# Hot-only rounds ahead of the shared ones, 176 columns scattered, and the dense matrix wiped by GpSimd

## The chip, the cores and the metric

The kernel runs on one core of a Trainium2 chip, as one program that holds two graph layers, two mixture-of-experts layers and all that lies between them. The metric is the device time of that core in microseconds, lower is better. A core has five engines with queues of their own, which meet only at semaphores: TensorE (PE in the profile, its weight loads PEld), VectorE (DVE), ScalarE (ACT), GpSimd (POOL) and SyncE (SP).

## The reference

The input is `x`, 3125 nodes of 256 features, and a list of 50,000 edges (`src`, `dst`, `edge_weight`). A node's `dst` is drawn as 3125 times the square of a uniform number, so nearly half of the edges end in the first 750 nodes. The part that this case is about is the layer norm, the product with `W` and the weighted sum over the edges:

```python
def _L0_gnn_ref(x, W, bias, edge_row, edge_col, edge_val):
    h = x @ W
    msgs = h[edge_col] * edge_val[:, None]
    agg = jax.ops.segment_sum(msgs, edge_row, num_segments=N_NODES)
    return agg + bias
...
def _L1_gnn_ref(x, edge_index, edge_weight, W_in, b_in, ...):
    row, col = (edge_index[0], edge_index[1])
    h = x @ W_in + b_in
    for l in range(N_LAYERS):
        msgs = edge_weight[:, None] * h[col]
        pooled = jax.ops.segment_sum(msgs, row, num_segments=N_NODES) + h
        ...
```

In the kernel a node's sum goes by its `src`, and what is gathered for an edge is the row of its `dst`. Two mixture-of-experts layers follow, one behind each graph layer. They and the second graph layer's three aggregations stay as they were.

## The kernel before

The change lies in the first 724 us, in two stages. `P` is 125 partitions, `NT` 25 blocks of 125 nodes, `SLOT` 128 edges to a tile.

**`stage_prepare`** sorts the edges. Each of the 125 partitions holds 400 edges (`EJ`, the columns). An edge's bucket (`EB`, 75 of them) is the block of its node and whether its gathered row is among the first 750 (`HOT`): bucket 0 to 24 hold the cold edges, 25 to 74 the hot ones in two groups. Every bucket is padded to pairs of tiles. The loop over the buckets in the VectorE block (line 678 on) takes each edge's place from products in PSUM. Then the edges are brought to their places by two ways that run side by side:

- The first `SCATTERED` = 192 columns go through memory: SyncE copies 16 columns at a time into `pay_st` and `idx_st` (lines 564, 565), GpSimd issues one indirect DMA per column (line 612, 192 in all). When all have landed SyncE reads the table back into `slots` (line 569).
- The other 208 columns (`PERMUTED`) go by products: class `Permute`. VectorE makes three one-hots to a column (lines 424, 426, 427), ScalarE three weighted copies (line 440), TensorE eight products that sum up in PSUM (line 453). VectorE then copies the sum out (line 431) and unpacks it (lines 470 to 472), and `merge` adds it to `slots` (lines 477 to 479), once the read-back has landed.

The sort lends space from the large matrix `A_hot` (`hot_room`), for its one-hots. So this space must be zero again before the next stage: 7,280 columns by ScalarE (line 779), 7,720 by VectorE (line 700). At the end of VectorE's block stand the owners (lines 702 to 710: for each pair of tiles the block of nodes it belongs to, from `ps_own`) and the lists (lines 713 to 723: where the hot tiles begin, how many rounds of each kind there are).

A stage is a block: all engines meet behind it, then the next begins.

**`stage_aggregate_nodes`** works in rounds of 16 tiles. A cold round gathers 16 times 128 rows by indirect DMAs on GpSimd (line 849), VectorE makes a one-hot for each tile (line 888), TensorE multiplies (line 874) and VectorE adds to `X` (line 907). A hot round gathers nothing. ScalarE makes `hot_targets` (lines 982 and 986, an absolute value and a relu), VectorE `hot_sources` (line 999), TensorE multiplies (line 1009), and VectorE adds to `A_hot` (line 1023). The ring of targets holds eight tiles, four pairs. The order of the rounds is written out by hand for each engine: first `both`, the smaller of the two counts, in which a quarter of a cold round (four tiles) takes turns with a quarter of a hot one (two pairs), then the cold rounds that are left, then the hot ones. GpSimd gathers a quarter when ScalarE has copied its indices (`stage`, lines 822 and 823) and the products of the same quarter of the round before are done. ScalarE stages quarter q of round i in quarter q of that round. The counts are known only on the chip, so each loop runs to the largest count that any input could need, in spans of four (`SPAN`), and skips by branches what is not there. The hot part of the result is then multiplied in the next block (lines 1130 to 1141).

## Time and profile before

| | us |
|---|---|
| median of 3 runs | 2835.36 (2832.05 to 2838.21) |
| the profiled execution | 2835.26 |
| its span | 2833.2 |
| PE busy | 2291.4 (81%) |
| POOL busy | 1280.9 (45%) |
| DVE busy | 1275.6 (45%) |
| ACT busy | 932.4 (33%) |

The profiled execution's own time stands beside the median of the runs, and its span is 2 us shorter than its time. The busy times say which engine works most over the whole, and not which wait ends last in a stage; that takes the stages one at a time. The chain of work that ended last covers the final mixture layer alone (22% of the span), and reaches nothing of the two stages that are changed. They have a barrier behind each, so what a stage takes is passed on to the end.

### The profile page before, as it was taken

Reading aid. Unit: us, or ns where it says so; the run is one execution under the profiler, and the core shown is the slowest. Engines: PE = TensorE matmul, PEld = TensorE weight load, DVE = VectorE, ACT = ScalarE, POOL = GpSimd, SP = SyncE. Lnnn points to the kernel's source line nnn. Section 1 sums busy time; section 2 is a strip of 40 time slices with the busy share of each in tenths; the row PEclk is TensorE's granted clock in tenths of the full one; section 3 lists DMA queues with packets and bytes.
Section 4 is the critical chain, followed back from the end, with each engine's and each line's share of the span. In section 5 each row is a group of like instructions: output and inputs, shape, how many; then the busy total and the mean of one; then the engine's idle time right before and its main releaser. Section 6 shows DMA issues by size and latency. Waiting matters only on the chain. (4 is left out here: it accounts for less than half of the span.)

```text
span 2833.2 us, 51817 instructions
## 1 busy us (share of the span) xinstructions
PE 2291.4 (81%) x13799; PEld 2043.2 (72%) x13799; DVE 1275.6 (45%) x3682; ACT 932.4 (33%) x2740; POOL 1280.9 (45%) x1341
## 2 busy tenths in 40 slices
PE   6999558887858966887567786668776899999999
PEld 4899548887757834777546776467763899999988
DVE  8899657776353343433343433434434521111121
ACT  5799557776011233000030000300003323333322
POOL 1477757773002452777507777067771011111041
PEclk9999779999967978999788998889987699999999
DMA  3100033332036943333314334033331379999822
GB/s 83 39 3 3 3 96 96 100 102 51 1 83 198 350 145 106 105 105 105 80 50 112 104 105 101 34 108 105 105 104 17 109 254 329 327 326 325 292 82 61
DMA packets 239350, 347.35 MB, mean 123 GB/s; under 512 B 56495, under 2 KB 188544, under 8 KB 238848
## 3 DMA queue, kind: packets, MB, share of 16 engines
q1 hardware_dynamic: 175886, 195.84, 21.4%
q0 software_dynamic: 60096, 146.86, 19.1%
q10 hardware_dynamic: 3250, 3.20, 0.4%
q8 instruction: 60, 0.98, 0.1%
q14 instruction: 58, 0.48, 0.1%
HBM read 306.68 MB, written 38.62 MB: 122 GB/s over the span
## 5 line engine op out<-in xcount | busy, mean ns | idle before, releaser
L849 POOL DMA_INDIRECT z_or_messages<-h_rows,agg_idx x672 | 639.0, 951 | 317.4 <-issue 190.4
L880 PE MATMUL ps<-z_or_messages 128*128 128x125 f32 x2688 | 384.1, 304 | 188.5 <-DMA z_or_messages<-h_rows,agg_idx 140.7
L880 PEld LDWEIGHTS ps<-z_or_messages 128*128 128x128 f32 x2688 | 363.0, 215 | 211.1 <-issue 146.6
L1520 POOL DMA_INDIRECT moe_room<-h_rows,moe_inverse x112 | 105.9, 946 | 554.4 <-PE ps L1610 390.6
L822 ACT CAST agg_idx<-slots 128x4 int32 x232 | 45.0, 194 | 839.2 <-PE ps L880 492.2
L907 DVE TENSOR_TENSOR h_features<-h_features,ps 128x250 f32 x336 | 139.0, 414 | 395.0 <-PE ps L880 332.3
L1779 ACT ACTIVATE moe_room<-ps,moe_b 128x128 f32<-128x128 f32 x560 | 163.1, 368 | 361.7 <-PE ps L1622 361.7
L1622 PE MATMUL ps<-moe_room 128*128 128x128 f32 x2240 | 273.0, 277 | 3.4 <-DVE moe_room L1831 1.8
L1622 PEld LDWEIGHTS ps<-moe_room 128*128 128x128 f32 x2240 | 260.0, 192 | 10.8 <-issue 4.6
L612 POOL DMA_INDIRECT payloads<-pay_st,idx_st x192 | 202.2, 1053 | 141.8 <-DMA idx_st<-slot_i 86.9
L1634 PE MATMUL ps<-moe_room 128*128 128x256 f32 x1120 | 260.8, 380 | 2.3 <-ACT moe_room L1779 1.7
L849 POOL DMA_INDIRECT agg_room<-h_rows,agg_idx x224 | 213.7, 954 | 97.4 <-issue 66.3
L1634 PEld LDWEIGHTS ps<-moe_room 128*128 128x128 f32 x1120 | 204.3, 190 | 27.0 <-issue 2.0
L888 DVE TENSOR_SCALAR z_or_messages<-col,agg_key 128x125 f32<-128x125 f32 x696 | 211.3, 362 | 26.6 <-ACT agg_key L823 26.6
L453 PE MATMUL ps<-perm_tile,perm_weighted 125*128 125x280 f32 x1664 | 214.8, 291 | 2.2 <-ACT perm_weighted L440 2.2
L453 PEld LDWEIGHTS ps<-perm_tile,perm_weighted 125*128 125x128 f32 x1664 | 214.6, 188 | 2.6 <-ACT perm_weighted L440 2.6
L440 ACT ACTIVATE perm_weighted<-permute_room 125x128 fp32r<-125x128 f32 x624 | 202.1, 392 | 12.0 <-DVE permute_room L424 2.8
L874 PE MATMUL ps<-agg_room 128*125 128x256 f32 x448 | 116.3, 405 | 96.2 <-DMA agg_room<-h_rows,agg_idx 95.6
L1009 PEld LDWEIGHTS ps<-hot_sources,hot_targets 128*125 128x125 f32 x1536 | 179.7, 191 | 16.3 <-issue 9.1
L1009 PE MATMUL ps<-hot_sources,hot_targets 128*125 128x125 f32 x1536 | 180.9, 275 | 11.4 <-issue 9.0
L1840 DVE TENSOR_TENSOR moe_room<-ps,moe_b 128x256 f32<-128x256 f32 x56 | 23.8, 425 | 351.2 <-PE ps L1634 351.2
L874 PEld LDWEIGHTS ps<-agg_room 128*125 128x125 f32 x448 | 83.2, 196 | 115.9 <-issue 98.2
(317 smaller groups left out, 3556.1 us busy)
## 6 DMA issues: line engine op xcount, KB each, us to landing
moe_room<-in_L_ffn_W1p_dram SPq DMA_DIRECT2D x56, 1024.0 KB, 6.4
moe_room<-in_L_ffn_W2p_dram SPq DMA_DIRECT2D x56, 1024.0 KB, 7.0
moe_room<-in_L_ffn_w_dram SPq DMA_DIRECT2D x112, 256.0 KB, 4.9
expert_out<-moe_room SPq DMA_DIRECT2D x112, 128.0 KB, 5.4
z_or_messages<-h_rows,agg_idx POOLq DMA_INDIRECT x672, 2.8
h_rows<-moe_xn SPq DMA_DIRECT2D x10, 625.0 KB
h_rows<-layer_rows SPq DMA_DIRECT2D x48, 128.0 KB, 1.7
agg_room<-h_rows,agg_idx POOLq DMA_INDIRECT x224
```

Source lines behind the costliest of these rows:

```text
L440: last = self.pg.nc.scalar.activation(self.weighted[:, u, x, :], self.place[:, u, :], ACT.Copy, scale=self.parts[:, bass.ds(i * long + c, ...
L453: last = nc.tensor.matmul(self.ps[:, x // 2, h, :], self.weighted[:, u, x, :], self.tile[:, u, h * (FILLED // 2):(h + 1) * (FILLED // 2)], ...
L612: g.indirect_dma_start(pg.pay_dram, bass.IndirectOffsetOnAxis(ap=idx_st[:, h, k:k + 1], axis=0), pay_st[:, h, k, :], None).then_inc(scat[8 ...
L849: self.pg.nc.gpsimd.indirect_dma_start(self.G[:, k, :], None, self.pg.H, bass.IndirectOffsetOnAxis(ap=self.idx[:, k:k + 1], axis=0)).then_ ...
L874: last = nc.tensor.matmul(out, self.S[:, k, :], self.G[:, k, :], start=(u == 0), stop=(u == PAIR - 1))
L880: last = nc.tensor.matmul(out[:, c, :], self.G[:, k, c * 128:(c + 1) * 128], self.S[:, k, :], start=(u == 0), stop=(u == PAIR - 1))
L888: self.pg.nc.vector.tensor_scalar(self.S[:, k, :], self.pg.col[:, 0:P], self.key[:, k, 0:1], self.key[:, k, 1:2], ALU.is_equal, ALU.mult). ...
L907: nc.vector.tensor_tensor(a, a, p, ALU.add).then_inc(self.s_acc, 1)
L1009: last = nc.tensor.matmul(block_psum(h)[:, d, :], T[:, k, d * P:(d + 1) * P], S[:, k, :], start=(u == 0), stop=(u == PAIR - 1))
L1622: last = nc.tensor.matmul(self.fc1_psum(t, f), w[:, k, f * 128:(f + 1) * 128], self.xt[:, t % self.RT, k, :], start=(k == 0), stop=(k == K ...
L1634: last = nc.tensor.matmul(ps[:, 6 + t % 2, 0:D], self.hid[:, t % self.RH, f, :], w[:, f, :], start=(f == 0), stop=(f == FK - 1))
L1779: last = a.activation(self.hid[:, t % self.RH, f, :], self.fc1_psum(t, f), ACT.Gelu, bias=self.b1_sb[:, bass.ds(e, 1), f])
```

## The change

It has five parts.

1. `SCATTERED` is 176 instead of 192, so `PERMUTED` is 224 instead of 208.
2. The space lent from `A_hot` (15,000 columns of fp32) is wiped by one memset on GpSimd behind its last scatter. The two wipes of ScalarE (line 779) and VectorE (line 700) go.
3. The owners of the hot pairs come from a second product beside `ps_own`, with weights (`hop`) in place of ones, and three VectorE instructions in place of eight. Two more products to TensorE, three small instructions near VectorE's start.
4. The lists are worked out inside the loop over the buckets, ahead of bucket 30, with one more count: `EXTRA`, the hot rounds that have no cold one beside them.
5. In `stage_aggregate_nodes` the hot-only rounds run first, then the shared ones, then the cold-only ones. Every loop is skipped as a whole where its count is reached already. ScalarE stages three quarters of the first cold round ahead of everything, and the later ones three quarters of a round earlier than before.

The diff, cut to what matters:

```diff
-FIRST, COLD, HOTTER, BOTH, ANY, PAIRS_FIRST = range(6)
-SCATTERED = 192
+FIRST, COLD, HOTTER, BOTH, EXTRA, PAIRS_FIRST = range(6)
+SCATTERED = 176
...
+LISTS_AT = 30
...
-        ps_own = pg.ps[:, 7, 0:EDGE_PAIRS]
+        ps_own, ps_hot = pg.ps[:, 7, 0:EDGE_PAIRS], pg.ps[0:1, 6, 0:EDGE_PAIRS]
...
-                pool.wait_ge(s_zero, 1)
+                pool.wait_ge(s_took, EB)
+                g.memset(hot_room[:, 0:lent], 0.0).then_inc(s_zero, 1)
+                pool.wait_ge(s_zero, 2)
...
+                for s, (first, n) in enumerate(SETS):
+                    at = hop[:, s:s + 1]
+                    step(v.tensor_scalar(at, pg.ident[0:SET, NT:NT + 1], -2.0 * N, float(P), ALU.mult, ALU.add))
+                    if s:
+                        step(v.scalar_tensor_tensor(at, pg.ident[0:SET, 0:1], -2.0 * N, at, ALU.mult, ALU.add))
...
+                    if b == LISTS_AT:
+                        list_at, end = buf["start"][0:1, NT:NT + 1], buf["start"][0:1, EB:EB + 1]
+                        step(v.tensor_copy(pg.lists[:, FIRST:FIRST + 1], list_at))
+                        step(v.tensor_scalar(pg.lists[:, PAIRS_FIRST:PAIRS_FIRST + 1], list_at, 1.0 / PAIR, None, ALU.mult))
+                        step(v.tensor_scalar(pg.lists[:, COLD:COLD + 1], list_at, 1.0 / ROUND, None, ALU.mult))
+                        step(v.tensor_tensor(row1[:, 0:1], end, list_at, ALU.subtract))
+                        step(v.tensor_scalar(rounds_at[:], pg.tiles[:, 0:HOT_ROUNDS], float(HR // PAIR), row1[:, 0:1],
+                                             ALU.mult, ALU.is_lt))
+                        step(v.tensor_reduce(row1[:, 1:2], rounds_at[:], AXIS.X, ALU.add))
+                        step(v.tensor_copy(pg.lists[:, HOTTER:HOTTER + 1], row1[:, 1:2]))
+                        step(v.tensor_copy(row1[:, 2:3], pg.lists[:, COLD:COLD + 1]))
+                        step(v.tensor_tensor(pg.lists[:, BOTH:BOTH + 1], row1[:, 1:2], row1[:, 2:3], ALU.min))
+                        step(v.tensor_copy(row1[:, 3:4], pg.lists[:, BOTH:BOTH + 1]))
+                        step(v.tensor_tensor(pg.lists[:, EXTRA:EXTRA + 1], row1[:, 1:2], row1[:, 3:4], ALU.subtract))
...
-                step(v.memset(hot_room[:, part * zeros:lent], 0.0))
                 dve.wait_ge(s_own, 1)
-                step(v.tensor_scalar(owner[:], ps_own[0:1, :], -1.0, None, ALU.add))
-                step(v.tensor_scalar(pg.owner_n[:], owner[:], float(P), None, ALU.mult))
-                step(v.tensor_copy(pg.owner_t[:], owner[:]))
-                step(v.tensor_scalar(ahead[:], owner[:], float(NT), None, ALU.is_ge))
-                for c in range(2, GROUPS + 1):
-                    step(v.scalar_tensor_tensor(ahead[:], owner[:], float(c * NT), ahead[:], ALU.is_ge, ALU.add))
-                step(v.tensor_scalar(ahead[:], ahead[:], -2.0 * N, float(GROUPS * N), ALU.mult, ALU.add))
-                step(v.scalar_tensor_tensor(ahead[:], owner[:], float(P), ahead[:], ALU.mult, ALU.add))
-                step(v.tensor_scalar(pg.owner_h[:], ahead[:], float(GROUPS * N - P), None, ALU.min))
-
-                first, end = buf["start"][0:1, NT:NT + 1], buf["start"][0:1, EB:EB + 1]
...
-                step(v.tensor_tensor(pg.lists[:, ANY:ANY + 1], row1[:, 1:2], row1[:, 2:3], ALU.max))
+                step(v.tensor_scalar(pg.owner_t[:], ps_own[0:1, :], -1.0, None, ALU.add))
+                step(v.tensor_scalar(pg.owner_n[:], ps_own[0:1, :], float(P), -float(P), ALU.mult, ALU.add))
+                step(v.tensor_scalar(pg.owner_h[:], ps_hot, float(GROUPS * N - P), None, ALU.add))
...
-                    last = nc.tensor.matmul(ps_own, pg.ones[0:n, :], later[0:n, s, :], start=(s == 0),
+                    nc.tensor.matmul(ps_own, pg.ones[0:n, :], later[0:n, s, :], start=(s == 0),
+                                     stop=(s == len(SETS) - 1))
+                    last = nc.tensor.matmul(ps_hot, hop[0:n, s:s + 1], later[0:n, s, :], start=(s == 0),
...
-                act.wait_ge(s_took, EB)
-                nc.scalar.copy(hot_room[:, 0:part * zeros].rearrange("p (a c) -> p a c", c=zeros),
-                               zero[0:P, :].unsqueeze(1).to_broadcast([P, part, zeros])).then_inc(s_wiped, 1)
                 norm.stored(act)
-                act.wait_ge(s_wiped, 2)
+                act.wait_ge(s_wiped, 1)
...
-            with eng.Fori(0, -(-limit // SPAN)) as o:
-                with eng.If(count > first + o * SPAN):
-                    with eng.Fori(0, SPAN) as s:
-                        i = first + (o * SPAN + s)
-                        with eng.If(count > i):
-                            body(i)
+            with eng.If(count > first):
+                with eng.Fori(0, -(-limit // SPAN)) as o:
+                    with eng.If(count > first + o * SPAN):
+                        with eng.Fori(0, SPAN) as s:
+                            i = first + (o * SPAN + s)
+                            with eng.If(count > i):
+                                body(i)
...
-                n, m, first, both = (agg.rounds(act, k) for k in (COLD, HOTTER, FIRST, BOTH))
+                n, extra, first, both = (agg.rounds(act, k) for k in (COLD, EXTRA, FIRST, BOTH))
                 act.sem_inc(s_dst, by_act(HR))
+                for q in range(3):
+                    agg.stage(act, 0, q)
                 stage_hot(act, first, 0, 0)
+
+                def stage_ahead(i, q):
+                    agg.stage(act, i + 1 if q else i, q - 1 if q else 3)
 
                 def both_lists(i):
                     for q in range(4):
-                        agg.stage(act, i, q)
+                        stage_ahead(i, q)
                         for h in range(q * EACH, (q + 1) * EACH):
-                            targets(act, first, i, h)
+                            targets(act, first, i + extra, h)
+
+                def cold_list(i):
+                    for q in range(4):
+                        stage_ahead(i, q)
 
                 def hot_list(i):
                     for h in range(HP):
                         targets(act, first, i, h)
 
+                rounds(act, extra, 0, HOT_ROUNDS, hot_list)
                 rounds(act, both, 0, BOTH_ROUNDS, both_lists)
-                rounds(act, n + 1, both, COLD_ROUNDS + 1, lambda i: agg.stage_round(act, n, i))
-                rounds(act, m, both, HOT_ROUNDS, hot_list)
+                rounds(act, n, both, COLD_ROUNDS, cold_list)
...
-                            hot_product(pe, i, h)
+                            hot_product(pe, i + extra, h)
...
+                rounds(pe, extra, 0, HOT_ROUNDS, hot_list)
                 rounds(pe, both, 0, BOTH_ROUNDS, both_lists)
                 rounds(pe, n, both, COLD_ROUNDS, cold_list)
-                rounds(pe, m, both, HOT_ROUNDS, hot_list)
...
+                rounds(dve, extra, 0, HOT_ROUNDS, hot_list)
                 rounds(dve, both, 0, BOTH_ROUNDS, both_lists)
                 rounds(dve, n, both, COLD_ROUNDS, cold_list)
-                rounds(dve, m, both, HOT_ROUNDS, hot_list)
```

GpSimd's queue at the end of `stage_prepare`, behind the loop of scatters; before:

```order
L607 REGISTER_ALU
L607 COMPARE_AND_BRANCH
L130 UNCONDITIONAL_BRANCH [waits slots_zeroed]
L1052 UNCONDITIONAL_BRANCH [waits barrier_Pool_Activation_PE_DVE_SP_gather]
L140 ISA
```

and in the change:

```order
L607 REGISTER_ALU
L607 COMPARE_AND_BRANCH
L616 MEMSET A_hot 125x15000 [waits ranks_taken]
L131 UNCONDITIONAL_BRANCH [waits slots_zeroed]
L1062 UNCONDITIONAL_BRANCH [waits barrier_Pool_Activation_PE_DVE_SP_gather]
L141 ISA
```

The memset stands between the last scatter and the barrier, and the barrier waits for it.

VectorE's queue at the end of the same stage, from the unpacking (`perm_got_i`) to the first addition of `merge`; before, where 19 instructions stand between:

```order
L472 TENSOR_SCALAR perm_got_i<-perm_got_i 128x560 [waits sort_chain]
L700 MEMSET A_hot 125x7720 [waits sort_chain]
L702 TENSOR_SCALAR owner<-ps 1x296 [waits owners,sort_chain]
L703 TENSOR_SCALAR owner_n<-owner 1x296 [waits sort_chain]
...
L723 TENSOR_TENSOR lists<-row 1x1 [waits sort_chain]
L477 TENSOR_TENSOR slots<-slots,permute_room 128x560 [waits payload_back,sort_chain]
```

and in the change, where three are left, all of them with their input in PSUM:

```order
L472 TENSOR_SCALAR perm_got_i<-perm_got_i 128x560 [waits sort_chain]
L473 TENSOR_SCALAR perm_got_i<-perm_got_i 128x560 [waits sort_chain]
L722 TENSOR_SCALAR owner_t<-ps 1x296 [waits owners,sort_chain]
L723 TENSOR_SCALAR owner_n<-ps 1x296 [waits sort_chain]
L724 TENSOR_SCALAR owner_h<-ps 1x296 [waits sort_chain]
L478 TENSOR_TENSOR slots<-slots,permute_room 128x560 [waits payload_back,sort_chain]
```

The wipe and the lists are gone from between them, and `merge` stands right behind the owners.

ScalarE's queue at the start of `stage_aggregate_nodes` (`agg_idx` and `agg_key` are a quarter of a cold round, `hot_key` the keys of eight hot tiles); before:

```order
L973 ISA [waits hot_targets,hot_sources]
L973 COPY hot_key<-slots 128x8x2
L974 ISA
L974 ACTIVATE hot_key<-slots 128x8
L951 UNCONDITIONAL_BRANCH
...
L822 ISA [waits agg0_hot]
L822 COPY agg_idx<-slots 128x4
L823 ISA
L823 COPY agg_key<-slots 128x8
```

and in the change:

```order
L822 CAST agg_idx<-slots 128x4 [waits agg0_hot,agg0_mm]
L823 COPY agg_key<-slots 128x8
...
L974 ISA [waits hot_targets,hot_sources]
L974 COPY hot_key<-slots 128x8x2
L975 ISA
L975 ACTIVATE hot_key<-slots 128x8
L951 COMPARE_AND_BRANCH
```

The pair of `agg_idx` and `agg_key` stands there three times ahead of the first hot key, and behind the loop's start come targets of hot tiles alone.

## Rows read from the trace of the kernel before

**Rows 1.** Busy, 99 to 319 us: length, PE, PEld, DVE, ACT, POOL, clock, DMA
```profile
99.00:319.00 220.00, 217.57 (x1668) 215.29 (x1667) 202.75 (x624) 206.08 (x636) 170.93 (x160) 1.00 0.05 7
```

**Rows 2.** Timeline, end of the sort: start, us, engine, what, [idle before <-releaser]
```profile
318.70 0.96 POOL L612 DMA_INDIRECT payloads<-pay_st,idx_st  x1 [0.30 <-issue]
...
359.11 0.95 POOL L612 DMA_INDIRECT payloads<-pay_st,idx_st  x1 [0.31 <-issue]
361.30 0.36 SPq L569 DMA_DIRECT2D slots<-payloads  x1
366.51 1.14 DVE L477 TENSOR_TENSOR slots<-slots,permute_room 128x560 f32<-128x560 f32 x1 [28.28 <-DMA slots<-payloads]
...
370.53 0.28 SPq L1154 DMA_DIRECT2D hot_rows<-h_rows  x1
```

**Rows 3.** Timeline, the permutation's first products, and VectorE behind it
```profile
106.99 2.22 PE L453 MATMUL ps<-perm_tile,perm_weighted 125*128 125x280 f32 x15 [2.19 <-ACT perm_weighted L440]
...
321.88 1.32 DVE L431 COPY permute_room<-ps 128x1120 f32<-128x1120 f32 x1 [2.92 <-PE ps L453]
...
324.27 0.69 DVE L472 TENSOR_SCALAR perm_got_i<-perm_got_i 128x560 int32<-128x560 int32 x1
...
333.17 0.45 DVE L702 TENSOR_SCALAR owner<-ps 1x296 f32<-1x296 f32 x1
```

**Rows 4.** Timeline, a memset on GpSimd in a later stage, and VectorE beside it
```profile
1445.97 5.31 POOL L2105 MEMSET h_features<- 128x6250 f32 x1 [47.79 <-PE ps L2024]
...
1447.62 3.68 DVE L2048 TENSOR_SCALAR layer_std<-layer_mv 128x2 f32<-128x2 f32 x1
1451.57 0.17 DVE L2051 RECIPROCAL layer_std<-layer_std 128x2 f32<-128x2 f32 x1 [0.27 <-ACT layer_std L2058]
```

**Rows 5.** Timeline, VectorE at bucket 30, and TensorE at the owners' products
```profile
59.76 1.58 DVE L683 COPY_PREDICATED ranks<-A_hot,ps 125x400 f32<-125x400 uint16 x3 [0.54 <-PE ps L749]
...
91.04 1.42 PE L761 MATMUL ps<-column_counts,ones 50*128 50x296 f32 x4
```

**Rows 6.** Timeline, start of the aggregation: first key, first gather, first product
```profile
373.39 0.21 ACT L973 COPY hot_key<-slots 128x16 f32 x1 [47.94 <-DVEq L812]
...
375.44 1.07 POOL L849 DMA_INDIRECT agg_room<-h_rows,agg_idx  x1 [15.38 <-ACT agg_key L823]
...
382.46 3.56 PE L874 MATMUL ps<-agg_room 128*125 128x256 f32 x8 [60.62 <-DMA agg_room<-h_rows,agg_idx]
```

**Rows 7.** Groups of the aggregation (371 to 724 us): busy, mean ns, idle before, releasers
```profile
L849 POOL DMA_INDIRECT agg_room<-h_rows,agg_idx x224 | 213.7, 954 | 97.4 <-issue 66.3 <-ACT agg_key L823 26.8 <-PE ps L874 4.3
L1009 PE MATMUL ps<-hot_sources,hot_targets 128*125 128x125 f32 x1536 | 180.9, 275 | 11.4 <-issue 9.0 <-ACT hot_targets L986 2.4
...
L874 PE MATMUL ps<-agg_room 128*125 128x256 f32 x448 | 116.3, 405 | 96.2 <-DMA agg_room<-h_rows,agg_idx 95.6 <-DVE X L907 0.2 <-DVE agg_room L888 0.2
```

**Rows 8.** Timeline, one quarter of a shared round on TensorE
```profile
543.27 1.99 PE L874 MATMUL ps<-agg_room 128*125 128x256 f32 x8 [0.51 <-DMA agg_room<-h_rows,agg_idx]
545.09 2.78 PE L1009 MATMUL ps<-hot_sources,hot_targets 128*125 128x125 f32 x24
```

**Rows 9.** Timeline, from the last gather to the next block
```profile
670.29 0.94 POOL L849 DMA_INDIRECT agg_room<-h_rows,agg_idx  x1 [0.31 <-issue]
...
677.54 2.78 PE L1009 MATMUL ps<-hot_sources,hot_targets 128*125 128x125 f32 x24
...
678.89 1.11 ACT L982 ACTIVATE hot_targets<-hot_col,hot_key 128x375 f32<-128x375 f32 x2 [6.03 <-issue]
...
699.68 1.11 ACT L982 ACTIVATE hot_targets<-hot_col,hot_key 128x375 f32<-128x375 f32 x2
...
707.03 1.09 ACT L982 ACTIVATE hot_targets<-hot_col,hot_key 128x375 f32<-128x375 f32 x2
...
717.44 0.34 DVE L999 TENSOR_SCALAR hot_sources<-col,hot_key 128x125 f32<-128x125 f32 x1
...
724.15 0.42 DVE L1138 TENSOR_TENSOR X<-X,bias_l 125x256 f32<-125x256 f32 x1 [6.38 <-PEq L130]
```

23 lines of the change are left out of this document (6 added, 17 removed).

## The prediction

> **What bounds the kernel now.** I read the busy times by stretch first, then the timeline of each engine where the change acts, because a barrier stands behind each stage and only the wait that ends last in a stage counts.
>
> The sort has two ways side by side, and they are not even. Between 99 and 319 us TensorE is busy for 217.6 of 220 us with the permutation, and GpSimd has issued 160 of its 192 scatters [rows 1]. The permutation's sum is copied out at 321.9, but the last scatter is issued at 359.1, the read-back starts at 361.3, `merge` at 366.5 after VectorE has idled 28.3 us for it, and the next block's first transfer is at 370.5 [rows 2, 3]. So the scatters set the end, then the read-back and `merge`: 370.5 - 360.1 = 10.5 us behind the last scatter. Each scatter takes 0.95 to 1.2 us plus 0.3 us of issue. The pace is 1.37 us beside the permutation (220 / 160) and 1.26 behind it ((359.11 - 318.70) / 32).
>
> The aggregation has 1536 hot and 448 cold matmul records [rows 7]. A hot round has 96 (8 pairs, 3 blocks, 2 tiles, 2 records each), a cold one 32, so there are 16 hot and 14 cold rounds: 14 shared, 2 hot-only, and `EXTRA` is 2. In the shared part GpSimd is the limit: 224 gathers of 0.95 + 0.30 = 1.25 us are 280.6 us, and from first to end they take 671.2 - 375.4 = 295.8 [rows 6, 9], so 15.2 us are stalls, most of them for ScalarE's keys (26.8 us less the 15.4 ahead of the first gather [rows 6, 7]). TensorE needs 1.82 + 2.78 = 4.6 us to a quarter, GpSimd 5.0 [rows 8]. Behind the last gather come 9.1 us of products, 9.0 us in which TensorE walks through empty loops, and 27 us of hot-only rounds with GpSimd idle, up to 716.3; the next block starts at 724.15 [rows 7, 9].
>
> **The sort, step by step.** *The start.* Three instructions on one column near VectorE's start, about 0.19 us each with their gap (0.17 for the small one in [rows 4]), stand on the chain: +0.6. The eleven for the lists ahead of bucket 30 take 2 us, but VectorE idles there 0.54 us for TensorE in every three buckets [rows 5], and four banks of prefixes lie between: I take +0.3. The scatters so start 0.9 later, less 0.1 for shorter columns: +0.8. The permutation starts behind the owners' products, which double: 1.42 us become 2.8 [rows 5], and ScalarE's norm waits for TensorE. So it starts 0.9 + 1.3 = 2.2 later, bounded by 0.9 (hidden) and 2.3.
>
> *The scatters.* 16 fewer. The permutation takes (321.88 - 106.99) / 208 = 1.033 us a column [rows 3], so 16 more are 16.5 us, and VectorE's loop goes on until 319 + 16.5 + 2.2 = 337.7. By then nearly all scatters are at the slow pace. The last of 176 started at 338.9 before (359.11 - 16 x 1.263); 14 or 15 of them lose 0.11, and with the start that is 338.9 + 1.6 + 0.8 = 341.3, ended at 342.2.
>
> *The wipe.* The memset of 6250 columns takes 5.31 us [rows 4], 0.85 ns a column, so 15,000 take 12.6. It can be issued from 342.5 on.
>
> *VectorE beside it.* Its copy of the sum starts at 321.9 + 16.5 + 2.2 = 340.6 and the three unpacking instructions run from 341.9 to 343.6 [rows 3]. They have one input in SBUF and their output there. In [rows 4] such an instruction on two columns, TENSOR_SCALAR of line 2048, takes 3.68 us and ends at 1451.30, which is when GpSimd's memset ends (1445.97 + 5.31 = 1451.28). A small one behind it takes 0.17. So it was held until the memset was done. Here the memset comes in the middle of the three: I take that it starts between two of them, at 342.9, ends at 355.5, and holds the last until then. Behind it: 0.5 for that instruction, three owners at up to 0.45 with gaps (1.5), `merge` 3.5 (366.51 to 370.03), barrier 0.5 [rows 2, 3]. The block ends at 361.5. The read-back is long there (341.9 + 0.8 + 0.5 + 5.2 is 348.4). Gain 370.5 - 361.5 = **9.0**. Without the hold the wipe itself ends last, at 355.5 to 356.2, and the gain is 14.
>
> The Trainium skill, SBUF — State Buffer, § Who interferes with whom, has the pair of ports that VectorE and GpSimd share as an exclusive lock: whoever starts first keeps it for the whole instruction. The trace agrees (3.68 us). The same section says that a VectorE instruction with two inputs in SBUF is held only by a GpSimd instruction that reads SBUF, and a memset only writes. By that `merge` may run beside the wipe, as rival 1 below has it; if it were held too, that rival would give some 2796 instead of 2793.
>
> VectorE's own wipe (6.5 us), ScalarE's (6.3) and the long list of small instructions go, but they lay in the 28.3 us of idle time: nothing. Of that cover about 3 us are left between owners and read-back.
>
> **The aggregation, step by step**, from the block's start (370.5 before). Before: 353.6 us to 724.15.
>
> *Hot-only rounds.* ScalarE's first key comes at +2.9 [rows 6]. Three stages (0.35 each) go ahead of the hot key: hot targets start at +4.7. Four pairs take 707.03 - 699.68 = 7.35 us on ScalarE [rows 9], 16 pairs 29.4: +34.1, TensorE's last product at +36. GpSimd gathers three quarters of the first cold round meanwhile, and the hot-only rounds hide that.
>
> *The walk.* Before, TensorE passed 12 empty turns (2 in the span, 3 and 7 whole spans) in 9.0 us, 0.75 each; ScalarE 10 in 6.03, 0.60 each [rows 9]. Between hot-only and shared rounds there are now 2 + 7 = 9: TensorE 6.7, ready at +42.7; ScalarE 5.4, at +39.5. The first cold product behind an idle time takes 3.56 us for 8 records, against 1.99 later on [rows 6, 8]: done at +46.2. ScalarE then stages the next round's first quarter: GpSimd goes on at +46.9.
>
> By the Trainium skill, Advanced Engine Details and Errata, § Control Flow Timing, a turn with two compares and three jumps would be an estimated 0.37 us, and the walk 3 us shorter. The rows have 0.60 and 0.75, and those stand in the sum.
>
> *Shared rounds.* 13 x 16 = 208 gathers at 1.2525 are 260.5, and 3 for stalls, since a quarter's keys are now staged as soon as its buffer is free: +310.4. Bounds: 0, and 15.2 as before. Products behind: 9.1, VectorE 1.5 more, then 6.4 less 4 empty turns (5 instead of 9, 2.4): **+325.0**. Gain 353.6 - 325.0 = **28.6**.
>
> *What else this moves.* A stage of ScalarE now waits for the cold product of the quarter before, and the targets of two hot pairs queue behind it. They need 0.4 + 2.1 + 2.0 = 4.5 us and TensorE comes to the second pair 1.6 + 2.8 + 1.6 = 6.0 us behind that product, so it doesn't wait. VectorE's work in a quarter is about 4.7 us, under GpSimd's 5.0. The later 2109 us are the same instructions with the same data: nothing.
>
> Sum: 2835.26 - 9.0 - 28.6 = 2797.7 for the profiled execution, which is 0.1 us off the median of the runs. I say 2797.5.
>
> **The rivals.**
> 1. *The unpacking is done before the wipe starts* (the leaving of the scatter loop costs 1 us, or the permutation's start is not delayed). Then the hold falls away. For: a gap of 0.6 us decides, and VectorE's own copy of the sum starts only 1.9 us before the memset can. Against: the doubled products delay it. 2835.3 - 14 - 28.6 = 2793.
> 2. *The gathers stall as before.* VectorE is near its limit, and if it is late with one-hots the keys are too. For: stalls were scattered over all rounds. Against: most are put down to ScalarE's keys [rows 7], which now come earlier. 12 us more: 2810.
> 3. *Slower: ScalarE and TensorE in turns.* If each quarter's cold product, stage, targets and hot products follow one another, a quarter takes 2.0 + 0.4 + 4.1 + 1.4 = 7.9 us instead of 5.0, 162 us over 56 quarters: 2960. It decides for slower from 37.6 / 56 = 0.67 above 5.0, at 5.7 us a quarter. Against: the slack of 1.5 us above.
>
> That the change doesn't do what it says would need `EXTRA` = 0, and the counts [rows 7] give 2.
>
> **How the numbers follow.** Forecast 0.50, no hold 0.28, stalls as before 0.17, slower 0.05. Forecast and no hold have in common the uncertainty of the walk, of the slow first product and of the stalls, some 5 us either way. The range from 2787 to 2811 takes in the no-hold case with the walk a few us shorter, and the stalls as before. A measurement of this kernel can tell 0.2% (5.7 us) from no change. Faster 0.94, same 0.01, slower 0.05.
>
> **What would show it.** In the profile after: the last scatter at 341 and the wipe of 12.6 us behind it; one of the three unpacking instructions with some 12 us that ends with the wipe, or none (rival 1); the next block at 361 or 356. In the aggregation: hot products from 7 us after the block's start, GpSimd waiting about 25 us for the fourth quarter's keys and then 1.25 us a gather without gaps (gaps over 10 us in sum are rival 2), TensorE's quarters at 5.0 us (5.7 or more is rival 3), and the next block 325 us after this one. A permutation that ends later than the read-back, or a time in the later stages that differs by over 3 us, would make the sum wrong in ways I have not priced.

## The result, and the profile after

| | before | after |
|---|---|---|
| median of the runs, us | 2836.78 (2832.05 to 2840.47, 4 runs) | 2801.53 (2799.85 to 2802.67, 4 runs) |
| profiled execution, us | 2835.26, span 2833.2 | 2800.41, span 2798.3 |
| start of the aggregation's block | 370.53 | 361.81 |
| start of the block behind it | 724.15 | 687.05 |

The ratio is 0.9876, 95% interval 0.9859 to 0.9893: 34.9 us less by the profiled executions, where the sum had 37.6. By the block starts the sort gave 8.7 us (forecast 9.0) and the aggregation 353.6 - 325.2 = 28.4 us (forecast 28.6); the later stages took 2.2 us back. So both terms came out within 0.3 us. The experiments show that one of them, the sort's, did so by luck.

The timeline at the end of the sort, after; it answers to [rows 2] and [rows 3]. Columns: start, length in us, engine, line, operation, and in brackets the idle time before it and what ended that.

```profile
340.05 0.96 POOL L612 DMA_INDIRECT payloads<-pay_st,idx_st  x1 [0.30 <-issue]
340.95 1.32 DVE L432 COPY permute_room<-ps 128x1120 f32<-128x1120 f32 x1 [3.04 <-PE ps L454]
341.01 12.62 POOL L616 MEMSET A_hot<- 125x15000 f32 x1
342.24 0.36 SPq L569 DMA_DIRECT2D slots<-payloads  x1
342.31 11.62 DVE L471 CAST perm_got_i<-permute_room 128x560 int32<-128x560 f32 x1
353.97 0.45 DVE L472 TENSOR_SCALAR perm_got_i<-perm_got_i 128x560 int32<-128x560 int32 x1
...
355.92 0.45 DVE L724 TENSOR_SCALAR owner_h<-ps 1x296 int32<-1x296 f32 x1
356.40 1.15 DVE L478 TENSOR_TENSOR slots<-slots,permute_room 128x560 f32<-128x560 f32 x1
...
358.77 1.15 DVE L480 TENSOR_TENSOR slots<-slots,perm_got_i 128x560 f32<-128x560 f32 x1
361.81 0.28 SPq L1164 DMA_DIRECT2D hot_rows<-h_rows  x1
```

The wipe starts in the moment in which the last scatter is done. VectorE's first unpacking instruction, a cast of 0.45 us by the lines behind it, takes 11.62 us and ends 0.3 us behind the memset. Then comes everything that the prediction had behind the hold, up to the end of `merge` at 359.92. But the next block starts at 361.81, 1.9 us later. Before the change that gap was 0.5 us (370.03 to 370.53, [rows 2]). Nothing in this timeline fills it; it is the first thing to ask about.

The timeline of the aggregation, after: its first key and first gather (against [rows 6]), the change from hot-only to shared rounds, and the end (against [rows 9]).

```profile
364.83 0.20 ACT L822 CAST agg_idx<-slots 128x4 int32<-128x4 f32 x1 [26.47 <-DVEq L1096]
...
366.04 0.61 ACT L983 ACTIVATE hot_targets<-hot_col,hot_key 128x375 f32<-128x375 f32 x1 [0.30 <-ACT hot_key L975]
366.08 1.06 POOL L849 DMA_INDIRECT agg_room<-h_rows,agg_idx  x1 [12.45 <-ACT agg_key L823]
...
401.22 0.20 ACT L822 CAST agg_idx<-slots 128x4 int32 x1 [5.61 <-issue]
...
402.37 0.94 POOL L849 DMA_INDIRECT agg_room<-h_rows,agg_idx  x1 [21.24 <-ACT agg_key L823]
...
404.00 3.77 PE L874 MATMUL ps<-agg_room 128*125 128x256 f32 x8 [6.59 <-issue]
...
409.15 0.94 POOL L849 DMA_INDIRECT agg_room<-h_rows,agg_idx  x1 [2.08 <-ACT agg_key L823]
...
670.64 0.95 POOL L849 DMA_INDIRECT agg_room<-h_rows,agg_idx  x1 [0.30 <-issue]
...
683.30 0.34 DVE L1000 TENSOR_SCALAR hot_sources<-col,hot_key 128x125 f32<-128x125 f32 x1
...
687.05 0.43 DVE L1148 TENSOR_TENSOR X<-X,bias_l 125x256 f32<-125x256 f32 x1 [3.41 <-PEq L131]
```

Its groups, 355 to 690 us; these answer to [rows 7]:

```profile
L849 POOL DMA_INDIRECT agg_room<-h_rows,agg_idx x224 | 214.9, 959 | 103.1 <-issue 64.6 <-ACT agg_key L823 38.5
L1010 PE MATMUL ps<-hot_sources,hot_targets 128*125 128x125 f32 x1536 | 183.3, 276 | 36.2 <-ACT hot_targets L987 32.5 <-DVE hot_sources L1000 3.8
...
L874 PE MATMUL ps<-agg_room 128*125 128x256 f32 x448 | 110.9, 391 | 21.2 <-DMA agg_room<-h_rows,agg_idx 8.9 <-issue 6.7 <-DVE agg_room L888 4.7
```

The gathers and products are as many and about as long as before. GpSimd waits more for ScalarE's keys (38.5 us against 26.8 in [rows 7]), yet 12.45 us of that lie ahead of the first gather and reach back into the sort, and 21.24 us lie under the hot-only rounds. That leaves 4.8 us. Of TensorE's 95.6 us of waiting for gathered rows before [rows 7], 60.6 lay ahead of its first product and reached back into the sort [rows 6]; the 35.0 within the rounds fall to 8.9. Its new idle time for hot targets must be read in the same way: of the 32.5 us, 27.3 lie ahead of the first hot product at 368.19 and reach back into the sort, 4.0 lie in the hot-only rounds, in which ScalarE works without a gap, and 1.1 behind them.

### The profile page after: what moved, and what is told of

Its sections match the earlier page's. It is cut to its first block and busy times, and to the rows that moved or that the text cites. A ratio compares the mean times of both kernels' runs of the same rounds, so it can differ in the third digit from the quotient of the medians.

```text
span 2798.3 us, 52461 instructions
## 1 busy us (share of the span) xinstructions
PE 2300.4 (82%) x13931; PEld 2049.3 (73%) x13931; DVE 1296.8 (46%) x3728; ACT 938.1 (34%) x2789; POOL 1280.2 (46%) x1326
## 5 line engine op out<-in xcount | busy, mean ns | idle before, releaser
L822 ACT CAST agg_idx<-slots 128x4 int32 (+1 forms) x233 | 45.7, 196 | 916.0 <-PE ps L880 445.6
L1789 ACT ACTIVATE moe_room<-ps,moe_b 128x128 f32<-128x128 f32 x560 | 163.2, 368 | 364.6 <-PE ps L1632 364.4
L612 POOL DMA_INDIRECT payloads<-pay_st,idx_st x176 | 188.6, 1072 | 136.6 <-DMA idx_st<-slot_i 85.1
L454 PE MATMUL ps<-perm_tile,perm_weighted 125*128 125x280 f32 x1792 | 231.4, 291 | 2.1 <-ACT perm_weighted L441 2.1
L454 PEld LDWEIGHTS ps<-perm_tile,perm_weighted 125*128 125x128 f32 x1792 | 231.1, 188 | 2.5 <-ACT perm_weighted L441 2.5
L441 ACT ACTIVATE perm_weighted<-permute_room 125x128 fp32r<-125x128 f32 x672 | 213.1, 391 | 17.4 <-DVE permute_room L425 16.0
L1010 PE MATMUL ps<-hot_sources,hot_targets 128*125 128x125 f32 x1536 | 183.3, 276 | 36.2 <-ACT hot_targets L987 32.5
L1010 PEld LDWEIGHTS ps<-hot_sources,hot_targets 128*125 128x125 f32 x1536 | 177.6, 190 | 47.3 <-ACT hot_targets L987 42.5
L1188 PE MATMUL ps<-z_or_places,gnn_w 128*128 (+1 forms) x312 | 92.1, 426 | 46.8 <-DMA agg_hot_rows<-h_rows 46.8
```

The source lines that it names most:

```text
L441: last = self.pg.nc.scalar.activation(self.weighted[:, u, x, :], self.place[:, u, :], ACT.Copy, scale=self.parts[:, bass.ds(i * long + c, ...
L454: last = nc.tensor.matmul(self.ps[:, x // 2, h, :], self.weighted[:, u, x, :], self.tile[:, u, h * (FILLED // 2):(h + 1) * (FILLED // 2)], ...
L612: g.indirect_dma_start(pg.pay_dram, bass.IndirectOffsetOnAxis(ap=idx_st[:, h, k:k + 1], axis=0), pay_st[:, h, k, :], None).then_inc(scat[8 ...
L1010: last = nc.tensor.matmul(block_psum(h)[:, d, :], T[:, k, d * P:(d + 1) * P], S[:, k, :], start=(u == 0), stop=(u == PAIR - 1))
L1789: last = a.activation(self.hid[:, t % self.RH, f, :], self.fc1_psum(t, f), ACT.Gelu, bias=self.b1_sb[:, bass.ds(e, 1), f])
```

## The experiments

My theory after the comparison: the two parts of the gain add; the keys staged ahead take the stalls away, the order takes the tail away; and at the sort's end the memset holds VectorE. Open was what fills 1.9 us behind `merge`.

### The halves apart

`sort_only` is the sort of the changed kernel with the aggregation of the kernel before, the whole function, of which this is the core on ScalarE:

```diff
-                rounds(act, extra, 0, HOT_ROUNDS, hot_list)
                 rounds(act, both, 0, BOTH_ROUNDS, both_lists)
-                rounds(act, n, both, COLD_ROUNDS, cold_list)
+                rounds(act, n + 1, both, COLD_ROUNDS + 1, lambda i: agg.stage_round(act, n, i))
+                rounds(act, m, both, HOT_ROUNDS, hot_list)
```

> The sort of the changed kernel (176 columns scattered, weighted owners, the wipe by GpSimd) with the aggregation of the kernel before, hot-only rounds last. Theory (the two gains add): the aggregation's block starts at 361.8, as in the changed kernel, 8.7 us earlier than the 370.5 of before, it then takes the 353.6 us of before, and the whole is 8 to 9 us faster than before: about 2827. Rival (the halves depend on each other, as through the place at which the lists are written or buffers that come free sooner): another length of the aggregation, by more than 1.5 us, and a gain outside 7 to 10 us.

`rounds_only` is the reverse, the sort of before with the changed aggregation, and with the one number that this needs more:

```diff
-                step(v.tensor_tensor(pg.lists[:, ANY:ANY + 1], row1[:, 1:2], row1[:, 2:3], ALU.max))
+                step(v.tensor_copy(row1[:, 3:4], pg.lists[:, BOTH:BOTH + 1]))
+                step(v.tensor_tensor(pg.lists[:, EXTRA:EXTRA + 1], row1[:, 1:2], row1[:, 3:4], ALU.subtract))
```

> The sort of the kernel before with the aggregation of the changed kernel (hot-only rounds first, three stages of keys ahead); the one more number that it needs, the count of hot-only rounds, is worked out among the others on VectorE. Theory: block start at 370.5 as before, block of 325.2 us as in the changed kernel instead of 353.6; some 2 us of it are lost in the later stages, as in the changed kernel: 26 to 28 us faster than before, about 2808. Rival (the loss of 2 us in the later stages belongs to the changed sort, since the data then lies otherwise in memory): here no loss, 28.4 us, and the time between the aggregation's end and the end of the kernel equals that of before.

Measured, the landmarks of each profiled execution (start of the aggregation's block, start of the next block, their difference, and from there to the end of the span):

| kernel | block at | next block at | aggregation | rest | ratio to before |
|---|---|---|---|---|---|
| before | 370.53 | 724.15 | 353.6 | 2109.0 | |
| after | 361.81 | 687.05 | 325.2 | 2111.2 | 0.9876 (0.9859 to 0.9893) |
| sort_only | 360.88 | 717.35 | 356.5 | 2111.6 | 0.9957 (0.9944 to 0.9971) |
| rounds_only | 370.58 | 696.99 | 326.4 | 2115.8 | 0.9900 (0.9874 to 0.9925) |

Each part taken in its own stage, the gains add: the block starts say 9.7 us for the sort and 27.2 for the aggregation, together 36.9 against 37.1 in the changed kernel. The ratios, 0.43% and 1.00%, agree with its 1.24% within their intervals. But what I had named as the sign of the rival is there in `sort_only`: its aggregation takes 2.9 us more than before, and its gain is outside 7 to 10 us, 12 by the ratio (8 to 16) and 6.8 by the start of the block behind the aggregation. 2.3 of the 2.9 us are stalls between its gathers (17.8 us against 15.5 in the kernel before, counted as below). In the ten traces whose aggregation is the changed kernel's the stage varies only from 325.0 to 326.9 us. Whether the sort reaches into the old aggregation or its stalls vary by themselves stays open.

The block start itself is good to 1 us. `sort_only` has the changed kernel's sort, and starts the next block 0.9 us sooner: its last scatter ended at 340.08 and not at 341.01, and the permutation's sum was copied out at 342.30 and not at 340.95. Of the ten traces in which this sort is the same up to there, seven are like `sort_only` in both and three like the changed kernel. What decides between the two isn't shown.

The rival on the loss in the later stages falls: the rest is no shorter in `rounds_only`. Over all 14 profiled executions of this study it lies between 2106.8 and 2118.4 us, and most of that is one stage, the first mixture of experts behind the hot products (324.9 to 333.2 us from GpSimd's first instruction in it to the next stage's first gather). The 2.2 us that the changed kernel lost there lie inside that spread, and prove nothing.

### Does the memset hold VectorE, and is that what ends the block?

`wipe_waits` sets the memset behind the unpacking:

```diff
                 pool.wait_ge(s_took, EB)
+                pool.wait_ge(s_unpacked, 1)
                 g.memset(hot_room[:, 0:lent], 0.0).then_inc(s_zero, 1)
...
                 perm.unpack(step)
+                dve.sem_inc(s_unpacked, 1)
```

> The changed kernel, with GpSimd's memset of 15,000 columns waiting until VectorE has done its three unpacking instructions (one more semaphore). Theory (the memset holds VectorE's SBUF-to-SBUF copies and nothing else was late): the copy that took 11.62 us takes 0.45, the unpacking is done by 343.8, the memset runs from about 344 to 356.6, the owners' instructions (from PSUM) run beside it. If merge, with two inputs in SBUF, isn't held by a memset either, it runs at 348 to 352 and the memset ends last: next block at 358 to 358.5, 3.5 us faster than the changed kernel, about 2798. If merge is held as the copy was: it starts behind the memset at 356.6, next block at 361.8, the same time as the changed kernel. Rival (VectorE was late for another reason, such as the permutation's sum): the copy stays long though no memset runs.

Its timeline:

```profile
343.74 0.45 DVE L471 CAST perm_got_i<-permute_room 128x560 int32<-128x560 f32 x1
...
345.34 12.60 POOL L617 MEMSET A_hot<- 125x15000 f32 x1 [5.19 <-DVEq L722]
...
346.78 1.16 DVE L478 TENSOR_TENSOR slots<-slots,permute_room 128x560 f32<-128x560 f32 x1
...
349.17 1.17 DVE L480 TENSOR_TENSOR slots<-slots,perm_got_i 128x560 f32<-128x560 f32 x1
366.13 0.28 SPq L1166 DMA_DIRECT2D hot_rows<-h_rows  x1
```

The hold is shown: the cast takes 0.45 us. `merge`, whose instructions have two inputs in SBUF, runs beside the memset in 1.16 us each, against 1.15 without one. The Trainium skill, SBUF — State Buffer, § Who interferes with whom, has a two-input VectorE instruction held only by a GpSimd instruction that reads SBUF. A memset only writes, and the trace agrees.

And yet the block ends 4.3 us later than in the changed kernel, 15.8 us behind `merge`, and the median, 2807.95 us, lies above the changed kernel's, with a ratio of 0.9898 (0.9871 to 0.9924; the intervals overlap). The copy is as expected, but every time of the next block that I had written down is wrong. The number that explains it stands in three traces: from the end of the memset to the next block it is 366.13 - 357.94 = 8.19 here, 361.81 - 353.63 = 8.18 in the changed kernel and 360.88 - 352.70 = 8.18 in `sort_only`. So GpSimd's end, not VectorE's, ended the sort.

`wipe_scalar` has no memset on GpSimd:

```diff
-                pool.wait_ge(s_took, EB)
-                g.memset(hot_room[:, 0:lent], 0.0).then_inc(s_zero, 1)
-                pool.wait_ge(s_zero, 2)
+                pool.wait_ge(s_zero, 1)
...
+                act.wait_ge(s_took, EB)
+                nc.scalar.copy(hot_room[:, 0:lent].rearrange("p (a c) -> p a c", c=250),
+                               zero[0:P, 0:250].unsqueeze(1).to_broadcast([P, lent // 250, 250])).then_inc(s_wiped, 1)
                 norm.stored(act)
-                act.wait_ge(s_wiped, 1)
+                act.wait_ge(s_wiped, 2)
```

> The changed kernel, with the whole wipe of 15,000 columns on ScalarE, as soon as the last bucket is taken, and none on GpSimd. Theory (GpSimd's memset held VectorE): ScalarE needs about 12.9 us (6.3 us for its half before) from 338.5 to 351.5 and holds nobody; VectorE unpacks at 342 to 343.7, the owners end at 345.5, merge follows the read-back at 347.5 to 351; the next block starts at 352 to 353, 9 to 10 us faster than the changed kernel, about 2792. Rival 1 (ScalarE's wipe ends last because it starts later, behind its products for the norm): block at 354 to 356. Rival 2 (any engine's writes into this room hold VectorE): a copy of some 10 us is still there and the time is that of the changed kernel.

```profile
339.43 12.69 ACT L780 COPY A_hot<-zero 125x15000 f32<-125x15000 f32 x1
...
343.47 0.45 DVE L471 CAST perm_got_i<-permute_room 128x560 int32<-128x560 f32 x1
...
348.84 1.20 DVE L480 TENSOR_TENSOR slots<-slots,perm_got_i 128x560 f32<-128x560 f32 x1
352.64 0.28 SPq L1165 DMA_DIRECT2D hot_rows<-h_rows  x1
```

As expected: nobody is held, the block starts 0.5 us behind ScalarE's wipe, 9.2 us earlier than in the changed kernel. Median 2794.59 us, ratio 0.9845 (0.9821 to 0.9870). Both the hold and GpSimd's late end had to go for this: without the hold alone `wipe_waits` got nothing, and without the 8.2 us alone `merge` would, by an estimate from the changed kernel's rows, have ended the block at 359.92 + 0.5 = 360.4, 1.4 us earlier.

### What are the 8.2 us?

Three kernels, each with a single execution. `half_memset` halves the memset and leaves 7,500 columns unwiped:

```diff
-                g.memset(hot_room[:, 0:lent], 0.0).then_inc(s_zero, 1)
+                g.memset(hot_room[:, 0:lent // 2], 0.0).then_inc(s_zero, 1)
```

> The changed kernel, with GpSimd's memset on the first 7,500 of the 15,000 columns only; the other half isn't wiped, so a part of the dense matrix is wrong. What is open: the next block starts 8.18 us behind the memset's recorded end in the changed kernel, in sort_only and in wipe_waits, though merge is done sooner. Theory F (a fixed time that GpSimd needs between its last instruction and the end of its block): memset from 341.0 to 347.3, VectorE's copy held until 347.6, merge done at 353.6, and the block at 347.3 + 8.2 = 355.5. Theory P (the memset lasts longer than recorded, 20.8 us for 15,000 columns): 10.4 us from 341.0 are 351.4, merge ends last at 353.6, block at 354.1. Theory H (my prediction's: the hold and merge end last and the barrier behind merge took 1.9 instead of 0.5): block at 354.1 to 355.5, so this run alone doesn't tell it from the others; the two beside it do.

```profile
340.05 6.38 POOL L616 MEMSET A_hot<- 125x7500 f32 x1
...
343.64 3.10 DVE L471 CAST perm_got_i<-permute_room 128x560 int32<-128x560 f32 x1
...
351.57 1.15 DVE L480 TENSOR_TENSOR slots<-slots,perm_got_i 128x560 f32<-128x560 f32 x1
354.62 0.28 SPq L1164 DMA_DIRECT2D hot_rows<-h_rows  x1
```

346.43 + 8.19 = 354.62, with `merge` done at 352.72: a fixed time (theory F), not a share of the memset. The hold again ends 0.3 us behind the memset.

`pool_waits` is `wipe_scalar` with GpSimd waiting and doing nothing:

```diff
                 pool.wait_ge(s_zero, 1)
+                pool.wait_ge(s_wiped, 2)
```

> wipe_scalar (the wipe on ScalarE, block start at 352.6), with GpSimd waiting at the end of its block until ScalarE's wipe is done at 352.1, and issuing nothing. Theory F1 (any late arrival of GpSimd at the block's end costs 8.2 us): next block at 352.1 + 8.2 = 360.3, 7.7 us slower than wipe_scalar. Theory F2 or P (the 8.2 us belong to an instruction of GpSimd, to its write-out or to a length that the record doesn't show): a wait adds nothing, block at 352.6 to 352.9.

```profile
339.57 12.69 ACT L781 COPY A_hot<-zero 125x15000 f32<-125x15000 f32 x1
...
360.51 0.28 SPq L1166 DMA_DIRECT2D hot_rows<-h_rows  x1
```

`pool_tiny` is `wipe_scalar` with a memset of 250 columns behind the same wait:

```diff
-                pool.wait_ge(s_zero, 1)
+                pool.wait_ge(s_wiped, 2)
+                g.memset(hot_room[:, 0:250], 0.0).then_inc(s_zero, 1)
+                pool.wait_ge(s_zero, 2)
```

> wipe_scalar, with GpSimd waiting until ScalarE's wipe is done at 352.1 and then wiping 250 of the columns again (0.2 us). Theory F1 or F2 (8.2 us fixed): block at 352.1 + 0.2 + 8.2 = 360.6. Theory P (in proportion to the memset): 352.8 to 353.2. If pool_waits shows no tail and this one does, it comes with the instruction and not with its length.

```profile
351.33 0.31 POOL L616 MEMSET A_hot<- 125x250 f32 x1 [10.02 <-ACT A_hot L782]
359.83 0.28 SPq L1167 DMA_DIRECT2D hot_rows<-h_rows  x1
```

The tail is 360.51 - 352.26 = 8.25 us behind a bare wait, and 8.19 behind a memset of 0.31. So it is paid by GpSimd's arrival at the end of this block, whether it came last from a memset or from a wait (theory F1). Both blocks start 7 to 8 us later than in `wipe_scalar`. Their single times, 2796.61 and 2797.46 us, are only 2 to 3 us longer, because the later stages happened to be short in them (2109.0 and 2109.5 us against 2115.4): for an effect of this size the landmark is the measurement, and one total is not.

`pool_later` asks whether the next block has this tail too. It makes GpSimd wait in the next block, in which it issues no DMA:

```diff
             def _(pool):
                 pg.clear_used(pool)
+                pool.wait_ge(s_bias, NT)
```

> The changed kernel, where in the next block (hot products with the dense matrix, 687.1 to 756.0), in which GpSimd has nothing but the clearing of semaphores, GpSimd waits until VectorE has added the last tile's bias, at about 753.1. Theory F1 (8.2 us for any late arrival of GpSimd at a block's end): the following block starts at 753.1 + 8.2 = 761.3, 5.3 us later, behind this block's start by 74.2 instead of 69.0. Rival (the 8.2 us are paid only in a block in which GpSimd has issued DMAs): 69.0 to 69.5.

```profile
753.65 0.41 DVE L1149 TENSOR_TENSOR X<-X,bias_l 125x256 f32<-125x256 f32 x1
...
755.90 0.75 DVE L257 BATCH_NORM_STATS2 stats<-X 125x6 f32<-125x256 f32 x2
...
756.95 0.20 DVE L1937 TENSOR_TENSOR moe_dif<-stats 125x25 f32<-125x25 f32 x1 [0.31 <-PEq L131]
```

GpSimd is released at 754.06 and the next block starts at 756.95, 0.3 us behind VectorE's last instruction and 2.9 behind the release: no tail of 8.2 us. The block takes 68.2 us. So the 8.2 us are paid in the one block tried in which GpSimd has issued DMAs (176 scatters and 16 direct ones in the sort), and not in the one tried in which it has issued none. The two blocks differ in more than that, as in the loop of scatters. That it is GpSimd settling its own DMA queue is the reading that fits, but only argued: all scatters had landed, since SyncE waits for them ahead of the read-back, and no record shows what GpSimd does. Two rivals fall by the changed kernel's trace: between 345 us and the block's start at 361.8 nothing moves in GpSimd's DMA queue, and no transfer of instructions is recorded for any engine. So it is neither data on the way nor the loading of code.

### The number of scatters

```diff
-SCATTERED = 176
+SCATTERED = 192
```

> The changed kernel with 192 columns scattered, as before the change. Theory (GpSimd's own end ends the block: last scatter, memset of 12.6 us, 8.2 us of leaving): 16 scatters at 1.26 are 20.2 us more, so the last one ends at 361.2, the memset at 373.8, the next block starts at 382.0, 20.2 later than in the changed kernel and 11.5 later than before the change: so at 192 columns the memset on GpSimd alone would have made the kernel's sort slower. VectorE's copy isn't held (the permutation is done 16.5 us earlier), merge follows the read-back at 367.5 to 371, or is held till 373.8 if the read-back isn't there when the memset runs and two-input instructions are held. Rival (the prediction's picture: barrier 0.5 behind the later of merge and memset): block at 374.3 to 377.4.

```profile
360.50 12.62 POOL L616 MEMSET A_hot<- 125x15000 f32 x1
361.74 0.36 SPq L569 DMA_DIRECT2D slots<-payloads  x1
366.87 1.19 DVE L478 TENSOR_TENSOR slots<-slots,permute_room 128x560 f32<-128x560 f32 x1 [34.97 <-DMA slots<-payloads]
...
382.62 0.28 SPq L1164 DMA_DIRECT2D hot_rows<-h_rows  x1
```

The block starts 20.8 us later than in the changed kernel and 12.1 us later than before the change, where the prediction's picture had at most 377.4. `merge`, beside the memset, is not held here either. The tail is 382.62 - 373.12 = 9.50 us this time, 1.3 more than in the nine traces with 176 scatters in which GpSimd ends the block; one run doesn't show whether it grows with the scatters. With either size the old kernel's sort doesn't depend on it: 360.06 + 9.5 is 369.6, and its `merge` ended at 370.03.

### The aggregation: order or staging?

`hot_last` puts the hot-only rounds back behind the shared ones on all three engines and leaves the keys staged ahead:

```diff
-                rounds(pe, extra, 0, HOT_ROUNDS, hot_list)
                 rounds(pe, both, 0, BOTH_ROUNDS, both_lists)
                 rounds(pe, n, both, COLD_ROUNDS, cold_list)
+                rounds(pe, m, both, HOT_ROUNDS, hot_list)
...
-                            hot_product(pe, i + extra, h)
+                            hot_product(pe, i, h)
```

> The changed kernel with the hot-only rounds behind the shared rounds again, as before the change, and ScalarE's keys still staged three quarters ahead. Theory (the order gives the time of the hot-only rounds and the empty loops, the staging ahead gives the stalls): block start at 361.8, first gather at 366.1, 224 gathers in 280 us with 3 to 5 us of stalls instead of the 15 to 18 of before and sort_only, so the last one at 650 to 651; behind it 9 us of products, about 9 us of empty loops and 27 us of hot-only rounds, up to 54 us to the next block, less 3 for the skipped list: next block at about 702, aggregation 340 us, 15 us slower than the changed kernel and 14 faster than the order of before. Rival (the stalls went because the hot-only rounds ran first and gave GpSimd a lead, not by the staging): stalls of 15 us or more are back, last gather at 661, aggregation 351 to 353.

Its groups, 355 to 690 us:

```profile
L849 POOL DMA_INDIRECT agg_room<-h_rows,agg_idx x224 | 215.4, 962 | 80.4 <-issue 66.4 <-SPq L131 12.4 <-ACT agg_key L823 1.5
...
L874 PE MATMUL ps<-agg_room 128*125 128x256 f32 x448 | 114.0, 399 | 57.8 <-DMA agg_room<-h_rows,agg_idx 57.1 <-DVE agg_room L888 0.3 <-issue 0.2
```

Gathers from 365.00 to 647.37: 282.4 us for 223 pitches of 1.2525, which are 279.3, so 3.1 us of stalls. `sort_only` needs 297.1 for the same, 17.8 of stalls. GpSimd's wait for keys is 1.5 us behind the first gather, against 13.0 in `sort_only`, whose 26.1 hold 13.1 ahead of it:

```profile
L849 POOL DMA_INDIRECT agg_room<-h_rows,agg_idx x224 | 214.0, 956 | 97.2 <-issue 66.1 <-ACT agg_key L823 26.1 <-PE ps L874 4.9
```

The staging alone takes the stalls; the rival (a lead from the hot-only rounds) falls. Block at 360.75, next block at 697.47, aggregation 336.7 us: 3.3 less than I expected: the last gather came some 2 us sooner behind the block's start, and from it to the next block it was 50.1 us where the expectation had about 51 (54 less 3). Median 2806.98, ratio 0.9896 (0.9875 to 0.9916).

`no_skip` takes out the test that passes over a list with no rounds left:

```diff
-            with eng.If(count > first):
-                with eng.Fori(0, -(-limit // SPAN)) as o:
...
+            with eng.Fori(0, -(-limit // SPAN)) as o:
...
```

> The changed kernel without the one test that leaves out a list's loops when it has no rounds left. The cold list is empty here and its loops are 7 whole empty spans. Theory (an empty turn costs 0.6 to 0.75 us on each engine and the last engine to be done pays it): VectorE is last at 683.3 and reaches the end of its block 3.7 us later; with 7 turns more the next block starts 4.2 to 5.2 us later, behind the last product or sum by 8 us instead of 3.7, and the aggregation takes 329.4 to 330.4 instead of 325.2. Rival (the turns are hidden): 325 to 326.

```profile
683.29 0.34 DVE L999 TENSOR_SCALAR hot_sources<-col,hot_key 128x125 f32<-128x125 f32 x1
692.24 0.43 DVE L1147 TENSOR_TENSOR X<-X,bias_l 125x256 f32<-125x256 f32 x1 [8.61 <-PEq L131]
```

VectorE's way out takes 8.61 us instead of 3.41, so 5.2 us for 7 empty turns, 0.74 each. The aggregation takes 331.3 us, 6.1 more; the other 0.9 lie ahead of VectorE's last instruction. By the Trainium skill, Advanced Engine Details and Errata, § Control Flow Timing, such a turn would be an estimated 0.37 us; the measurement decides, and it is twice that. The total of this one run, 2812.80 us, is 12 over the changed kernel's profiled execution, 7 of it in the later stages (2118.4 us), which are the same instructions.

So the aggregation's 28.4 us are, by these runs: 11.5 for the order (336.7 - 325.2), 5.2 for the skipped list, and the remainder of 12 for the keys staged ahead. The remainder fits the stalls, which are 12.4 us less in `hot_last` than before the change (3.1 against 15.5).

### A version that beats both

`wipe_both` is `wipe_scalar` with VectorE taking the last 2,750 columns while it waits for the permutation's sum:

```diff
-                nc.scalar.copy(hot_room[:, 0:lent].rearrange("p (a c) -> p a c", c=250),
+                nc.scalar.copy(hot_room[:, 0:12250].rearrange("p (a c) -> p a c", c=250),
...
+        step(v.memset(rest, 0.0))
         dve.wait_ge(self.s_mm, PERMUTED + PR)
```

> wipe_scalar with VectorE taking the last 2,750 of the 15,000 columns, in the gap in which it waits for the permutation's sum (339.2 to 342.1). Theory: VectorE's part takes 2.3 to 2.5 us and hides in the gap, ScalarE's part ends at 339.4 + 10.4 = 349.8, merge ends last at 350.0 to 350.1, and the next block starts at 350.6, 2 us earlier than with wipe_scalar and 11 us earlier than in the changed kernel: about 2791, 10 to 11 us under the changed kernel. Rival (GpSimd's end of the block, 8.2 us behind its last scatter's end at 341, is at 349.2 and doesn't decide; were it 1.5 us later it would): block at 351 to 352.

```profile
339.49 10.40 ACT L782 COPY A_hot<-zero 125x12250 f32<-125x12250 f32 x1
339.77 2.35 DVE L431 MEMSET A_hot<- 125x2750 f32 x1 [0.52 <-issue]
...
350.67 0.28 SPq L1167 DMA_DIRECT2D hot_rows<-h_rows  x1
```

Block start at 350.67, 11.1 us earlier than in the changed kernel. Median 2791.95 us (2788.63 to 2795.83, 5 runs), ratio 0.9847 (0.9833 to 0.9860) against 0.9876 (0.9859 to 0.9893). The landmark shows the step; the two intervals touch. Against `wipe_scalar` (0.9845) its 2 us can't be told by totals. `merge`, GpSimd's tail (339.95 + 8.2 = 348.1) and ScalarE's wipe (349.89) now end within about 2 us of each other, so this end of the sort is balanced for 176 scatters.

## Why the prediction was right, and where it was not

- **The scatters.** Predicted to start 0.8 later and end at 342.2; they start at 99.05 (99.62 before), 0.6 sooner, and end at 341.0. The small instructions on VectorE do cost: SyncE's first copy of the indices goes out 1.4 us later, for a forecast of 0.9. But the first scatter follows that copy after 2.76 us and no longer after 4.70. Before:

```profile
94.92 0.72 SPq L565 DMA_DIRECT2D idx_st<-slot_i  x1
...
99.62 1.07 POOL L612 DMA_INDIRECT payloads<-pay_st,idx_st  x1 [83.54 <-DMA idx_st<-slot_i]
```

and after:

```profile
96.29 0.72 SPq L565 DMA_DIRECT2D idx_st<-slot_i  x1
...
99.05 1.06 POOL L612 DMA_INDIRECT payloads<-pay_st,idx_st  x1 [83.31 <-DMA idx_st<-slot_i]
```

It is 2.76 or 2.77 us in all twelve traces of the changed sort, and 4.70 and 4.81 in the two of the old one. The sum has no such term, and no run shows what takes the 1.9 us away.

- **The permutation.** Its copy-out was forecast at 340.6 and came at 340.95; its first product moved from 106.99 [rows 3] to 109.56, 2.6 us for a forecast of 2.2. Of these, 1.45 us are there when the owners' products start (92.49, for 91.04 in [rows 5]), where the forecast had 0.9; 1.1 come behind, where it had 1.3 for their doubling.
- **The wipe.** 12.62 us for 12.6. It ran from 341.0 to 353.6 and not from 342.9 to 355.5, because the scatters ended sooner and GpSimd passed from the last one to the memset without a gap.
- **The hold.** The mechanism is shown (11.62, 9.35, 3.10 and 0.45 us for the same cast under four placings of the memset). The memset started ahead of all three unpacking instructions and not between two of them, so it caught the first and not the last.
- **The end of the block: the step that failed.** "`merge` 3.5 (366.51 to 370.03), barrier 0.5 ... The block ends at 361.5." `merge` ended at 359.92, and the block at 361.81, not for a barrier, but because GpSimd needs 8.2 us from its last instruction to the end of this block. I read the 0.5 from a place [rows 2] where VectorE was last and GpSimd had been done for 10.5 us, and used it where GpSimd had been done for only 6.3 us when `merge` ended. That the number agrees to 0.3 us is the chance of two errors: `merge` was done 1.1 us sooner than the 361.0 of the sum, and 1.4 us more lay behind it. `sort_only`, with the same sort, ended it at 360.88.
- **Rival 1 was mispriced by the same step.** It rested on "the wipe itself ends last, at 355.5 to 356.2, and the gain is 14" for the case without a hold. With GpSimd's 8.2 us behind a wipe that ends there, the block would start at 363.7 to 364.4 by an estimate, hold or no hold. Two runs have no hold: `wipe_waits`, with the memset 4.3 us later than in the changed kernel and the block 4.3 us later too, and `scatter_192`, with the block 9.5 us behind the memset. The two medians near this rival's 2793 (2794.59 and 2791.95) are of kernels with no wipe on GpSimd.
- **Hot-only rounds and walk.** Hot targets start at +4.2, for +4.7; ScalarE through the walk at +39.4 and TensorE at +42.2, for +39.5 and +42.7; 5.61 and 6.59 us of walk, for 5.4 and 6.7; GpSimd goes on at +47.3, for +46.9.
- **Shared rounds.** Last gather done at +309.8, for +310.4. Stalls 1.9 us in place of 3. `hot_last` shows that the reason given (keys staged as soon as the buffer is free) is the cause.
- **The end.** +325.2, for +325.0. Rival 2 (stalls as before) and rival 3 (ScalarE and TensorE in turns) did not occur: from the 18th gather on none starts over 1.45 us after the one before.
- **The later stages.** "The same instructions with the same data: nothing." The one profile shows 2.2 us; the spread between the executions of all these kernels is 11.6, so the step is neither shown nor refuted to better than that.
